# Mamba pass of a decoder layer: a new order of the work, and diagonal B tiles kept in DRAM

**Profile.** How to read it: one execution, slowest core, us unless ns; L and a number is a source line. 1 busy time by engine, 2 the same in 40 slices (tenths; PEclk the granted TensorE clock), 3 DMA queues, 4 the chain that set the end, 5 groups by cost and what they waited for, 6 DMA issues and landing times. The chain is left out here.

```text
span 2681.8 us, 38529 instructions
## 1 busy us (share of the span) xinstructions
PE 2475.2 (92%) x15616; PEld 1461.2 (54%) x15616; DVE 1942.1 (72%) x2241; ACT 1403.5 (52%) x2106; POOL 1755.6 (65%) x973
## 2 busy tenths in 40 slices
PE   6899999999999999999999998886899999999997
PEld 3556556556555655655655565653445545554543
DVE  3888897897998889789889889872354564465453
ACT  3576567467557656746755765650234334343332
POOL 0899789878889978988987998991331431333130
PEclk9999999999999999999999998998899999999998
DMA  4656665656656666575675667556000000000000
GB/s 159 138 123 141 177 145 122 182 128 135 172 127 139 143 175 144 125 187 124 138 186 118 134 140 168 122 123 226 8 1 32 32 1 32 32 18 15 17 16 16
DMA packets 99776, 292.20 MB, mean 109 GB/s; under 512 B 9360, under 2 KB 43664, under 8 KB 76944
## 3 DMA queue, kind: packets, MB, share of 16 engines
q0 software_dynamic: 27648, 167.78, 32.0%
q1 hardware_dynamic: 71952, 121.95, 13.0%
HBM read 104.89 MB, written 17.04 MB: 45 GB/s over the span
## 5 line engine op out<-in xcount | busy, mean ns | idle before, releaser
L781 POOL TENSOR_TENSOR mamba_ring<-mamba_ring,mamba_c_row 128x1024 f32<-128x1024 f32 x512 | 1284.2, 2579 | 188.2 <-DVE mamba_ring L664 186.3
L664 DVE TENSOR_TENSOR_SCAN mamba_ring<-mamba_ring,ps 128x512 f32<-128x512 f32 x1024 | 1177.5, 1201 | 154.5 <-PE ps L341 142.3
L535 ACT ACTIVATE mamba_ring<-mamba_delta,mamba_a_neg 128x512 f32<-128x512 f32 x1024 | 666.3, 713 | 478.0 <-DMA mamba_ring<-mamba_ring 339.6
L341 PEld LDWEIGHTS ps<-mamba_diag_b,mamba_v_t 64*128 64x128 f32 x8192 | 509.1, 191 | 364.8 <-issue 242.7
L341 PE MATMUL ps<-mamba_diag_b,mamba_v_t 64*128 64x128 f32 x8192 | 604.1, 289 | 86.8 <-DVE mamba_ring L664 85.7
L251 PE MATMUL ps<-mamba_xt,mamba_wu 128*128 128x512 f32 x512 | 252.9, 622 | 25.6 <-DMA mamba_wu<-w_u 13.7
L1444 POOL TENSOR_TENSOR xf_pr<-xf_pr,xf_top 128x1232 f32<-128x1232 f32 x32 | 75.0, 2343 | 277.3 <-DVE xf_top L1362 277.3
L309 PE MATMUL ps<-mamba_xt,mamba_wres 128*128 128x512 f32 x512 | 255.6, 622 | 0.0
L364 PE MATMUL ps<-mamba_ident,mamba_ring 128*128 128x128 f32 x1536 | 190.7, 281 | 35.2 <-DMA mamba_ring<-mamba_ring 30.1
L797 POOL DMA_DIRECT2D mamba_ring<-mamba_ring x192 | 174.6, 909 | 41.8 <-POOL mamba_ring L781 35.4
L364 PEld LDWEIGHTS ps<-mamba_ident,mamba_ring 128*128 128x128 f32 x1536 | 172.1, 144 | 47.6 <-DMA mamba_ring<-mamba_ring 23.5
(11 more groups left out here) (108 smaller groups left out, 3003.6 us busy)
## 6 DMA issues: line engine op xcount, KB each, us to landing
mamba_ring<-mamba_ring POOLq DMA_DIRECT2D x128, 1024.0 KB, 7.6
mamba_c_row<-c_rows SPq DMA_DIRECT2D x32, 1024.0 KB, 10.4
mamba_ring<-mamba_ring POOLq DMA_DIRECT2D x64, 512.0 KB, 6.7
mamba_wu<-w_u SPq DMA_DIRECT2D x64, 256.0 KB, 3.4
mamba_wres<-w_res SPq DMA_DIRECT2D x64, 256.0 KB, 3.0
mamba_xt<-x_t SPq DMA_DIRECT2D x8, 1024.0 KB, 9.4
mamba_xres<-x SPq DMA_DIRECT2D x32, 256.0 KB, 9.1
x<-mamba_xres SPq DMA_DIRECT2D x32, 256.0 KB, 3.3
```

The source lines that it names most:

```text
L341: m = nc.tensor.matmul(ps[:, 2 * s + i, tb * P:(tb + 1) * P], v_t[g % 2][i * H:(i + 1) * H, tb * P:(tb + 1) * P], diag_b[i * H:(i + 1) * H ...
L535: a = nc.scalar.activation(ring[:, q % NR, i, :], delta[:, d, :], ACT.Exp, scale=a_neg[:, d, 2 * k + i:2 * k + i + 1])
L664: m = nc.vector.tensor_tensor_scan(ring[:, r, i, :], ring[:, r, i, :], both[:, bass.ds(i, T, 2)], 0.0, ALU.mult, ALU.add)
L781: nc.gpsimd.tensor_tensor(ring[:, q % NR], ring[:, q % NR], c_row[:, 2 * k:2 * k + 2, :], ALU.mult).then_inc(c_done, 1)
```

**Old kernel.**

- median of three runs: 2680.76 us (2675.92 to 2685.65)
- profiled execution, its own time: 2683.62 us
- span of its trace: 2681.8 us
- granted TensorE clock, mean: 0.969 of full speed
- TensorE (PE) busy: 2475.2 us (92%)
- VectorE (DVE) busy: 1942.1 us (72%)
- GpSimd (POOL) busy: 1755.6 us (65%)
- ScalarE (ACT) busy: 1403.5 us (52%)

**Computes.**

```python
xr = x @ W_in.T
xc, res = xr[..., :1024], xr[..., 1024:]
u = silu(causal_conv4(xc) + b_conv)                  # per channel
x_dbl = u @ W_xproj.T                                # 32 dt | 16 B | 16 C
dt, B, C = x_dbl[..., :32], x_dbl[..., 32:48], x_dbl[..., 48:]
delta = softplus(dt @ W_dt.T + b_dt)                 # 1024 channels
dA  = exp(delta[..., None] * A)                      # 16 states a channel
dBu = delta[..., None] * B[:, :, None, :] * u[..., None]
h_t = dA_t * h_{t-1} + dBu_t                         # along 512 steps
y = (h * C).sum(states) + u * D
out = (y * silu(res)) @ W_out.T
x1 = layernorm(x + out)
```

**Patch.**

- The diagonal B tiles of batches 1 to 7 are no longer multiplied out by VectorE. The ring's last slot is set to zero and stored four times, which blanks a 2 MB buffer in DRAM. For each batch two stores scatter the B values, two floats a piece, onto the diagonals, and eight loads bring the tiles back, each when the products of the same k of the batch's last group are issued. Batch 0 still makes its tiles.
- The projections of the next batch are spread over five groups and not four, and what follows them moves by a group; the output products are placed anew.
- The delta products of two groups run as a pair, each on one half of TensorE's rows; two copies of weights on GpSimd at the start prepare this.
- The layer norm's last step moves from VectorE to ScalarE, and ScalarE issues the decays of a group in another order (DECAYS).

```diff
-    B0, C0 = DTR + 1, DTR + 1 + NS
+    B0, C0 = DTR + 1, P // 2 + DTR + 1
     NU = NS // 2
     NC = NU // 2
     H = P // 2
     NG = NB * ND
     TOTAL = NG * NU
     AHEAD = 3
+    DECAYS = ((3,), (), (4,), (5,), (6,), (7, 8), (9,), (10,))
     EARLY = 4
+    FIRST_U = (0, 2, 4, 5, 6)
+    TWO_U = (0, 1, 4)
...
-        diag_b = sb("diag_b", [P, NU, TT, H, 2])
+        diag_b = sb("diag_b", [P, TT, NU, H, 2])
...
+        def o1_bank(tb):
+            return BANK_A if tb in (1, 2) else BANK_B
...
+            return d if b == 0 and d < EARLY else 4 + d % 2
...
+            def blank_diag():
+
+                sp.wait_ge(blanked, 1)
+                for tb in range(TT):
+                    sp.dma_start(diag_dram[:, tb * 2 * T:(tb + 1) * 2 * T],
+                                 ring[:, NR - 1].rearrange("p i t -> p (i t)")).then_inc(blank_stored, 16)
+
+            def store_diag(b):
+                sp.wait_ge(bcol_ready, b + 1)
+                if b == 1:
+                    sp.wait_ge(blank_stored, 16 * TT)
+                else:
+                    for k in range(NU):
+                        sp.wait_ge(diag_loaded[k], 16 * (b - 1))
+                width = diag_dram.shape[1]
+                for i in range(2):
+                    corners = bass.AP(diag_dram.tensor, i * H * width, [[width + 2, H], [P, TT * NU], [1, 2]])
+                    sp.dma_start(corners, b_col[i * H:(i + 1) * H].rearrange("p a (k n) -> p (a k) n", n=2)
+                                 ).then_inc(diag_stored, 16)
+
+            def load_diag(b, k):
+                sp.wait_ge(dbu_ready, (b * ND - 1) * NU + k + 1)
+                if k == 0:
+                    sp.wait_ge(diag_stored, 32 * b)
+                sp.dma_start(diag_b[:, :, k].rearrange("p a t n -> p a (t n)"),
+                             diag_dram.rearrange("p (a k c) -> p a k c", a=TT, k=NU)[:, :, k, :]
+                             ).then_inc(diag_loaded[k], 16)
...
+            blank_diag()
 
             for b in range(NB):
                 feeds = b + 1 < NB
                 for d in range(ND):
                     g = b * ND + d
-                    n = (b + 1) * ND + 2 * d
                     if d == ND - 1 and feeds:
+                        for k in (0, 1, 2):
+                            load_diag(b + 1, k)
                         load_c(b + 1, 0)
-                    if feeds and d < 4:
-                        for m in (n + 2, n + 3):
+                        for k in (3, 4):
+                            load_diag(b + 1, k)
+                    if feeds and d < 5:
+                        n = (b + 1) * ND + FIRST_U[d]
+                        for m in range(n + 2, n + 4 if d in TWO_U else n + 3):
                             if m < NG:
                                 load_wu(m)
-                    if b >= 1 and d in (2, 3):
-                        for tb in (2 * d - 4, 2 * d - 3):
+                    if b >= 1 and d in (3, 5):
+                        for tb in (d - 3, d - 2):
                             store(b - 1, tb)
                     if g + 2 < NG:
                         load_wres(g + 2)
                     if d == ND - 1 and b + 2 < NB:
                         load_xt(b + 2)
-                    if d == 4:
+                    if d == 5:
                         load_x(b)
-                    if d == 4 and feeds:
+                    if d == 5 and feeds:
                         store_c(b + 1)
+                        store_diag(b + 1)
                     if d == ND - 1 and feeds:
                         for p in range(1, NC):
+                            load_diag(b + 1, p + 4)
...
+            def dt_pair(b, d):
+
+                if d == 4:
+                    pe.wait_ge(vt_ready, b * ND + 4)
+                    pe.wait_ge(y_taken, b * ND + 2)
+                elif d == 6:
+                    pe.wait_ge(y_taken, b * ND + 3)
+                    pe.wait_ge(vt_ready, b * ND + 5)
+                elif b >= 1 and d == 0:
+                    pe.wait_ge(xdbl_ready, b + 1)
+                    pe.wait_ge(y_taken, (b - 1) * ND + 5)
+                    pe.wait_ge(vt_ready, (b - 1) * ND + 7)
                 elif b >= 1:
-                    if d == 0:
-                        pe.wait_ge(bcol_ready, b + 1)
-                    elif d == 1:
-                        pe.wait_ge(r_taken, (b - 1) * ND + 6)
-                    elif d == 2:
-                        pe.wait_ge(vt_ready, (b - 1) * ND + 7)
-                    else:
-                        pe.wait_ge(y_taken, (b - 1) * ND + 5)
-                nc.tensor.matmul(ps[:, dt_bank(b, d), :], wdt[:, d, :], xdbl[:], start=True,
-                                 stop=True).then_inc(dt_proj, 1)
+                    pe.wait_ge(vt_ready, (b - 1) * ND + 8)
+                    pe.wait_ge(y_taken, (b - 1) * ND + 6)
+                for t0 in (0, T // 2):
+                    for i in range(2):
+                        m = nc.tensor.matmul(ps[:, dt_bank(b, d + i), t0:t0 + T // 2], wdt[i * H:(i + 1) * H, d + i, :],
+                                             xdbl[i * H:(i + 1) * H, t0:t0 + T // 2], start=True, stop=True,
+                                             tile_position=(i * H, 0))
+                m.then_inc(dt_proj, 2)
...
                 if g % ND == 0:
-                    pe.wait_ge(diag_ready, (g // ND) * NU + k + 1)
+                    b = g // ND
+                    if b == 0:
+                        pe.wait_ge(diag_ready, k + 1)
+                    else:
+                        pe.wait_ge(diag_loaded[k], 16 * b)
                 if q >= 2:
...
+                if feeds and d < 5:
+                    n = (b + 1) * ND + FIRST_U[d]
                     if k < 2:
                         u_product(n, BANK_A, [2 * k, 2 * k + 1])
-                    if k in (4, 5):
+                    if k in (4, 5) and d in TWO_U:
                         u_product(n + 1, BANK_A, [2 * k - 8, 2 * k - 7])
-                if k == 2:
+                if k == (4 if d == 6 else 2):
                     res_product(g, [0, 1])
-                if k == (6 if d < 5 else 4):
+                if k == (6 if d < 5 else 5 if d == 6 else 4):
                     res_product(g, [2, 3])
-                if feeds and d == 4:
+                if feeds and d == 5:
                     if k in (1, 2):
                         x_product(b + 1, [2 * k - 2, 2 * k - 1])
                     if k in (4, 5):
                         x_product(b + 1, [2 * k - 4, 2 * k - 3])
                     if k == 7:
                         b_columns(b + 1)
-                if d >= MOST[0] + 1:
-                    tb = 2 * (d - MOST[0] - 1)
-                    if k < 2:
-                        out_first(b, tb, [2 * k, 2 * k + 1] if tb else [[0, 1], [2]][k])
-                    if k in (4, 5):
-                        out_first(b, tb, [k if tb else k - 1])
-                    if k == 6:
-                        out_first(b, tb + 1, [0, 1, 2])
-                    if k == 7:
-                        out_first(b, tb + 1, list(range(3, MOST[tb + 1])))
+                if (d, k) == (5, 6):
+                    out_first(b, 0, [0, 1])
+                if (d, k) == (6, 0):
+                    out_first(b, 0, [2])
+                if (d, k) == (6, 1):
+                    out_first(b, 0, [3, 4])
+                if d == 6 and k in (2, 3, 6):
+                    out_first(b, 1, {2: [0, 1], 3: [2], 6: [3, 4]}[k])
+                if d == 7 and k in (1, 5):
+                    out_first(b, 2, {1: [0, 1, 2], 5: [3, 4, 5]}[k])
+                if d == 7 and k in (6, 7):
+                    out_first(b, 3, {6: [0, 1], 7: [2, 3]}[k])
+                if back and (d, k) == (0, 0):
+                    out_first(b - 1, 3, [4, 5])
                 if k == 4 and g >= 1:
                     y_transposes(g - 1)
-                if d == 2 and k == 6:
-                    for e in (4, 5):
-                        dt_product(b, e)
-                if d == 3 and k < 2:
-                    dt_product(b, 6 + k)
-                if feeds and d == 5 and k in (5, 6, 7):
-                    for e in {5: [0], 6: [1, 2], 7: [3]}[k]:
-                        dt_product(b + 1, e)
-                if back and (d, k) == (0, 7):
-                    pe.wait_ge(vt_ready, g + 2)
-                    out_second(b - 1, 0, y_bank(g))
+                if (d, k) == (2, 6):
+                    dt_pair(b, 4)
+                if (d, k) == (4, 0):
+                    dt_pair(b, 6)
+                if feeds and (d, k) == (6, 0):
+                    dt_pair(b + 1, 0)
+                if feeds and (d, k) == (7, 0):
+                    dt_pair(b + 1, 2)
                 if back and (d, k) == (1, 0):
                     pe.wait_ge(y_taken, g - 1)
+                    out_second(b - 1, 0, y_bank(g))
+                if back and (d, k) == (2, 0):
+                    pe.wait_ge(y_taken, g - 1)
                     out_second(b - 1, 1, y_bank(g))
```

(179 more changed lines are left out.)

34 lines of the change are left out of this document (8 added, 26 removed).

**Effect.** Faster: a run takes 3.3% less time than it did.

| | before | after |
|---|---|---|
| median | 2682.12 us (2675.92 to 2685.65, 4 runs) | 2592.36 us (2590.08 to 2593.15, 4 runs) |
| span of the trace | 2681.8 us | 2588.0 us |
| granted TensorE clock, mean | 0.969 | 0.975 |
| TensorE busy | 2475.2 us | 2419.2 us |
| VectorE busy | 1942.1 us | 1823.6 us |

The ratio is 0.9666 (95% interval 0.9647 to 0.9686): 90 us faster, where 44 us were forecast.

What follows compares the result with a forecast made beforehand. The prediction took the first pass as bound by TensorE, with stalls between engines on top. Its sum, 8 x (4.2 + 5 - 3) = 50, less 3 and some for the tail, gave about 42 us off, to 2638 us, range 2590 to 2695.

Steps and rivals of the forecast that it cites:

- the sign: Whole kernel: predicted faster, with chances of faster 0.72, same 0.08, slower 0.20.
- the pass taken as bound by TensorE, with stalls on top: First pass: TensorE nearest its limit, 214 of 230 us, against 200 for VectorE and 198 for GpSimd.
- the 18.5 us a batch taken off VectorE: First pass: diagonal multiplies (54.7 us a 1000 us window) and norms (28.1 us) leave VectorE, 18.5 us a batch.
- 5 us of TensorE's waits: TensorE's scan waits, 10 us a batch: half back through lighter VectorE, later decays and spread projections.
- 3 us a batch for DMA traffic: Last and first group: tiny stores and 2 MB of loads a batch lengthen the merges; charged 3 us a batch.
- the pairing: Delta products on TensorE, 8.5 us a batch: paired in half-row tiles they take half, saving 4.2 us, all on the path.
- The feared slower case: Stores and loads hold back merges or first diagonal products 8 us more a batch than charged: about 2700 us; slower 0.20.
- The decays issued later: ScalarE's decay order: one of three reasons for regaining 5 us a batch of TensorE's scan waits; no size of its own.

**Why the prediction had the sign right and half of the size.**

The measured change is 90 us (2682.12 to 2592.36 us, ratio 0.9666), the forecast was 44.

**The cause.** VectorE was given less to do. With its diagonal multiplies put back into the changed kernel, and the DMA traffic that replaces them left out, it took 2626.44 us, and with the norm's last step put back as well 2674.84 us: 82 of the 90 us. TensorE's new order, the paired products and the decay order together left 8 us without that relief. Of the 84.3 us by which that last trace is longer, 50.4 are idle time of TensorE, and 33.9 are its same instructions taking longer (2453.1 us instead of 2419.2), at a mean granted clock of 0.962 instead of 0.975.

**The step that failed: the pass taken as bound by TensorE, with stalls on top.** The prediction took the engine with the highest mean busy time for the bound of the pass, and booked the 18.5 us a batch taken off VectorE only as part of 5 us of TensorE's waits, 40 us in all for this, the decay order and the spread projections together. Against that it charged 3 us a batch for DMA traffic, so at most 2 us a batch, 16 us in all, were left for what cost 82 when it was undone. In the stretch of the norms VectorE was busy for 32.50 of 32.71 us, TensorE for 30.55; with the norms alone moved to ScalarE in the kernel before, TensorE's idle time in this stretch and the next, 2.16 and 0.49 us, was gone, and the two took 54.5 us instead of 57.5. So there VectorE had held TensorE up. The prediction's own rows had VectorE ahead of TensorE (27.34 against 26.32 of 29.00 us) in a stretch that holds diagonal multiplies. It also had no term for TensorE's clock: TensorE's busy time fell by 56.0 us over the trace, of which the paired products give 29.7.

**Where luck came in.** TensorE's idle time fell by 37.8 us over the trace, near the 40 that were forecast, so the size of this term alone does not show the error; its reason does. The forecast came to half of the change because VectorE's relief was priced far too low and the pairing too high (34 us, where undoing it cost 5), and these errors offset each other. The figures of the runs do not add up to 90 us either, as each was measured with the other parts in place.

**What VectorE's time was made of.** Much of it was waiting inside an instruction for GpSimd. On the scans, which read one operand from PSUM, the duration hardly moves (1186 to 1223 ns before). A norm instruction took 520 ns at the least, 1784 at the median and 3087 at the most; a diagonal multiply 659, 664 and 4320. In 1000 us there were 36 multiplies of 1518 ns on the mean and 16 norms of 1799 ns, so by their shortest durations an estimated 36 x 0.859 + 16 x 1.279 = 51 of 83 us were waiting. Of the 56 multiplies for the second to the eighth batch 15 took longer than 0.67 us (1.94 to 4.32), and each of them began under a GpSimd multiply and ended 0.56 us after the end of one; of the 32 norms of the trace 14 took longer than 0.55 us (1.16 to 5.28), and each ended 0.3 us after the end of one. None of the other 41 multiplies began with more than 0.07 us of a GpSimd multiply left, and beside the other 18 norms GpSimd ran none. The timeline of the kernel before shows a diagonal multiply that was held up and one that was not:

```profile
936.21 4.98 POOL L781 TENSOR_TENSOR mamba_ring<-mamba_ring,mamba_c_row 128x1024 f32<-128x1024 f32 x2
...
939.06 3.91 DVE L653 TENSOR_TENSOR mamba_diag_b<-mamba_eye,mamba_b_col 128x512 f32<-128x512 f32 x1
940.85 1.56 POOL L803 TENSOR_TENSOR mamba_u<-mamba_gate,mamba_u 128x512 f32<-128x512 f32 x1
942.89 2.32 DVE L664 TENSOR_TENSOR_SCAN mamba_ring<-mamba_ring,ps 128x512 f32<-128x512 f32 x2
945.13 0.66 DVE L653 TENSOR_TENSOR mamba_diag_b<-mamba_eye,mamba_b_col 128x512 f32<-128x512 f32 x1
945.29 2.72 POOL L781 TENSOR_TENSOR mamba_ring<-mamba_ring,mamba_c_row 128x1024 f32<-128x1024 f32 x1 [2.88 <-DVE mamba_ring L664]
```

The first, 3.91 us, starts under a GpSimd multiply and ends 0.56 us after GpSimd's next one (940.85 + 1.56 = 942.41); the second starts with GpSimd idle and takes 0.66 us. The scan behind the first comes late, and GpSimd then stands 2.88 us for it. The Trainium skill, SBUF — State Buffer, section "Who interferes with whom", says that VectorE instructions with two SBUF inputs, or in a mode that uses two ports, share a port pair with GpSimd, which one of them holds for a whole instruction while the other stands. The trace agrees that one stands for the other: 3.91 us against 0.66 us for the same multiply. But the held multiply stood through a second GpSimd instruction as well, which began 1.79 us after it, so here the wait was longer than one instruction. No run here took the port alone away, so that it is the port is not shown by a run, and how the 82 us divide between this waiting and plain work is not measured.

**The paired delta products, forecast to save 4.2 us a batch, all on the path.** The saving on TensorE is real: 64.9 to 35.2 us in the whole trace, 3.7 us a batch. The path was wrong for at least half of it. With the products of a pair run one after the other the changed kernel took 2597.48 us, 5 us more, where 4.2 us a batch are 34. In the fourth batch two stretches grew by the whole lengthening of TensorE's work, 0.85 and 0.87 us; in two others it fell into idle time that TensorE had anyway.

**The charge of 3 us a batch for the DMA traffic.** No wait shows it. Where stores and loads fall (24.18 and 28.30 us), TensorE was busy for 23.50 and for all of 28.30 us, with a DMA share of 0.86 and 1.04. The merges landed in 7.8 us (median) instead of 7.6, the smaller ones in 7.2 instead of 6.7. The loads landed in 8.0 us and no wait for them is among the larger ones. The feared slower case, tiny stores that hold back the merges, did not come. The cost of the traffic by itself, without the multiplies that it replaces, was not measured.

**The decays issued later, forecast to give part of TensorE's waits back.** Right in sign and small: 11 us in the kernel before (2671.54 against 2682.46), 16 us in the changed kernel (2608.59 with the old order). ScalarE's wait for merges, 188.3 us a 1000 us window before, looked like the largest stall and was mostly free: with the new order alone it fell to 86.9 us, TensorE's wait for scans stayed (45.6 and 44.4 us), and 11 us were gained.

What stays open: what VectorE's relief alone would give in the old order was not tried as a whole. The norm alone, moved to ScalarE there, gave 25 us (2657.6 against 2682.46), while in the new order norms back on VectorE cost 48 us, in places chosen for the experiment and not those of before. A part of these 48 us is clock: TensorE's busy time rose by 23.8 us (2429.3 to 2453.1) as the norms went back, with the same instructions, and the mean granted clock fell from 0.972 to 0.962.

**What to carry to other kernels.**

Look for the bound stretch by stretch, not in the mean: here an engine at 72% of the span set the pace in a stretch of which it was busy for 99%. Where the minimum and the maximum duration of one operation with one shape lie far apart, as here 0.52 and 3.09 us, look in the timeline for what the long ones wait for; taking such an operation off its engine can free the chain behind it as well as the time itself. A long wait in the list of waits is worth removing only if the engines behind it are late; here the longest one gave 11 to 16 us, while putting back the work taken off VectorE, much of it waits that count as busy, cost 82.

**What the runs showed of the hardware.**

A stall of TensorE cost more than its length here. With diagonals and norms back on VectorE, the stretch from 792.82 to 820.57 us had a mean granted clock of 0.94; cut into slices of 2 us:

```profile
796.00:798.00 2.00, 1.10 (x9) 0.65 (x8) 2.00 (x3) 1.99 (x4) 0.73 (x1) 1.00 0.46 108
798.00:800.00 2.00, 0.13 (x2) 0.17 (x2) 2.00 (x3) 1.97 (x3) 0.20 (x1) 0.93 0.06 24
800.00:802.00 2.00, 1.95 (x17) 1.66 (x17) 1.96 (x3) 1.98 (x3) 2.00 (x1) 0.50 0.04 8
802.00:804.00 2.00, 2.00 (x17) 1.78 (x18) 2.00 (x2) 1.99 (x5) 2.00 (x3) 0.72 0.32 66
804.00:806.00 2.00, 2.00 (x6) 0.91 (x5) 2.00 (x3) 0.66 (x2) 1.70 (x2) 1.00 0.98 197
```

TensorE was busy for 0.13 of 2 us, then ran a slice at 0.50, the level of 1.2 GHz, and was back at 2.4 GHz by 804 us. Its 189 instructions took 24.80 us in this stretch and 23.32 in the changed kernel's (766.81 to 791.49), at a clock of 1.00. Over the whole trace its same 15744 instructions took 2453.1 us against 2419.2, at a mean granted clock of 0.962 against 0.975. The changed kernel has such a stretch too, 816.00 to 845.24 us, at 0.94.

The DMA engines moved 288 GB/s at a share of 1.04 in the stretch of the loads, with two stores of 2048 pieces of 8 bytes before it (median 9.7 us from issue to landing), while TensorE was busy for all of it; the loads of C's rows (c_row) landed in 12.2 us (median) instead of 10.4.
